# The ternary down projection: maxima with tokens on partitions, weights rounded to integers, and the second rotation half in slots of the early visits

### Which function is being tuned?

```python
def act_quant(x):      # per token
    scale = 127.0 / jnp.clip(jnp.max(jnp.abs(x), axis=-1, keepdims=True), EPS)
    q = jnp.clip(jnp.round(x * scale), -128.0, 127.0) / scale
    ...
def weight_quant(w):   # whole matrix
    scale = jnp.clip(jnp.mean(jnp.abs(w)), EPS)
    q = jnp.clip(jnp.round(w / scale), -1.0, 1.0) * scale
    ...
def h_bitlinear(x, w):
    xq = act_quant(fwht(x))          # x: tokens x 8192 here
    wq = weight_quant(w)             # w: 2048 x 8192 here
    return jnp.einsum('bsh,oh->bso', xq, wq)
...
return h_bitlinear(jax.nn.silu(gate) * up, w_down)
```

### What does the change do?

The maximum: the rotation for it is made with the tokens on the partitions (four matmuls of 128 tokens each, `z8` as the stationary operand), so that one reduce with absolute value, straight from PSUM, gives a column of `maxc`. The rounding: VectorE multiplies into an int16 tile, ScalarE turns that into bf16 in `z8`. The weights: ScalarE scales into int32, VectorE clamps to -1 and 1. TensorE waits for the weights by piece, and for the rounded first half by block: the first visit runs between the blocks of that rounding. The second half has a table of slots, `ROT`, one slot after every four matmuls of visits 1 to 7. `td` has 16 places instead of 14. Loads of `h2t` and stores of the output move from the GpSimd queue to that of SyncE, and a barrier of all engines ahead of the stage is gone.

```diff
+ROT = [[] for _ in range(112)]
+for _u in range(64):
+    ROT[3 * _u // 4].append(("max", _u))
+    ROT[52 + 15 * _u // 16].append(("quant", _u))
+ROT[50].append(("row", 0))
+ROT[52].append(("row", 1))
...
         for k in range(64):
-            self.tensor_h64(e, k, 0)
-        self.tensor_tokmax(e, c, "zrun", "z_max", 64)
+            self.tensor_h64max(e, k, 0)
         self.tensor_tokrow(e, c, "dg2")
         self.tensor_tokrow(e, c, "dg2")
-        for k in range(64):
+
+        for k in range(4):
             self.tensor_h64(e, 64 + k, 0)
...
                 for j in range(64):
-                    if j % 16 == 0:
-                        e.wait_ge(s("q_dd"), 4 * v + j // 16 + 1)
-                    if j % 16 == 8:
-                        e.wait_ge(s("q_da"), 4 * v + j // 16 + 1)
-                    p = (8 * v + j // 8) % 14
+                    if j % 8 == 0:
+                        e.wait_ge(s("q_td"), 8 * v + j // 8 + 1)
+                    if v == 0:
+                        if j < 60:
+                            self.tensor_h64(e, 68 + j, 0)
+                        e.wait_ge(s("zq"), j + 1)
+                    p = (8 * v + j // 8) % 16
...
-                    if v < EARLY and j % 4 == 3:
...
+                    if 1 <= v < EARLY and j % 4 == 3:
+                        for kind, u in ROT[16 * (v - 1) + j // 4]:
+                            if kind == "max":
+                                self.tensor_h64max(e, 128 + u, 512)
+                            elif kind == "quant":
+                                self.tensor_h64(e, 192 + u, 512)
+                            else:
+                                self.tensor_tokrow(e, c, "dg2")
...
+    def tensor_h64max(self, e, u, n0):
+
+        b, s, pb = self.b, self.s, self.pb
+        tb, q = divmod(u % 64, 16)
+        self.tensor_h64bank(e, u)
+        for k in range(4):
+            o = (4 * q + k) * T + n0 + tb * 128
+            x = e.matmul(pb[u % 4][:, k * 128:(k + 1) * 128], b["z8"][:, o:o + 128], b["h64d"], start=True, stop=True)
+        x.then_inc(s("h64_mm"), 1)
...
     def vector_zmax(self, e, ni, k):
-        b, s = self.b, self.s
-        a = 64 * ni + k
-        if k == 0:
-            e.memset(b["zrun"], 0.0)
-            e.drain()
-        e.wait_ge(s("z_abs"), a + 1)
-        e.tensor_tensor(b["zrun"], b["zrun"], b[f"za{a % 3}"], OP.max).then_inc(s("z_max"), 1)
-        e.drain()
+
+        b, s = self.b, self.s
+        u = 128 * ni + k
+        e.wait_ge(s("h64_mm"), u + 1)
+        e.tensor_reduce(b["maxc"][:, 64 * ni + k:64 * ni + k + 1], self.pb[u % 4][:, 0:512], AX.X, OP.max,
+                        apply_absolute_value=True).then_inc(s("z_mx"), 1)
...
-    def vector_zquant(self, e, ni, k):
-        b, s = self.b, self.s
+    def vector_zpr(self, e, ni, k):
+
+        b, s = self.b, self.s
+        a = 64 * ni + k
         u = 128 * ni + 64 + k
-        tmp, o = b[f"qt{k % 2}"], k * T + 512 * ni
         e.wait_ge(s("h64_mm"), u + 1)
-        e.tensor_tensor(tmp, self.pb[u % 4][:, 0:512], b[f"zbc{ni}"], OP.mult).then_inc(s("z_pr"), 1)
-        e.drain()
-        e.tensor_scalar(b["z8"][:, o:o + 512], tmp, MAGIC, MAGIC, OP.add, OP.subtract).then_inc(s("zq"), 1)
+        if a >= 2:
+            e.wait_ge(s("zq"), a - 1)
+        e.tensor_tensor(b[f"qt{a % 2}"], self.pb[u % 4][:, 0:512], b[f"zbc{ni}"], OP.mult).then_inc(s("z_pr"), 1)
 
     def vector_td(self, e, i):
 
         b, s = self.b, self.s
-        w = b[f"fdw{i % 4}"]
-        e.wait_ge(s(f"tw_ld{i % 4}"), 16 * (64 + i // 4 + 1))
-        if i % 2:
-            e.tensor_scalar(w, w, b["abc3"][:, 9:10], b["abc3"][:, 8:9], OP.max, OP.min).then_inc(s("q_cl"), 1)
-            return
-        if i >= 14:
-            e.wait_ge(s("t_d"), i - 13)
-        e.tensor_scalar(b["sgn7"], w, b["abc3"][:, 5:6], None, OP.is_lt)
-        e.drain()
-        e.scalar_tensor_tensor(b["td"][:, (i % 14) * 1024:(i % 14 + 1) * 1024], w, b["abc3"][:, 2:3],
-                               b["sgn7"], OP.is_gt, OP.subtract).then_inc(s("q_dd"), 1)
-        e.drain()
+        e.wait_ge(s("q_dr"), i + 1)
+        if i >= 16:
+            e.wait_ge(s("t_d"), i - 15)
+        e.tensor_scalar(b["td"][:, (i % 16) * 1024:(i % 16 + 1) * 1024], b[f"fdw{i % 4}"].bitcast(I32),
+                        -1.0, 1.0, OP.max, OP.min).then_inc(s("q_td"), 1)
...
-    def scalar_zabs(self, e, a):
...
+    def scalar_zq(self, e, a):
+
+        b, s = self.b, self.s
+        o = (a % 64) * T + 512 * (a // 64)
+        e.wait_ge(s("z_pr"), a + 1)
+        e.activation(b["z8"][:, o:o + 512], b[f"qt{a % 2}"], AF.Identity).then_inc(s("zq"), 1)
 
     def scalar_td(self, e, i):
 
         b, s = self.b, self.s
         w = b[f"fdw{i % 4}"]
-        e.wait_ge(s("q_cl"), (i + 1) // 2)
-        e.activation(w, w, AF.Identity, bias=b["magic"][:, 0:1], scale=b["abc3"][:, 10:11])
-        e.drain()
-        if i >= 14:
-            e.wait_ge(s("t_d"), i - 13)
-        e.activation(b["td"][:, (i % 14) * 1024:(i % 14 + 1) * 1024], w, AF.Identity,
-                     bias=b["magic"][:, 1:2]).then_inc(s("q_da"), 1)
+        e.wait_ge(s(f"tw_ld{i % 4}"), 16 * (64 + i // 4 + 1))
+        e.activation(w.bitcast(I32), w, AF.Identity, scale=b["abc3"][:, 10:11]).then_inc(s("q_dr"), 1)
```

More of the change, by code:

```diff
@@ L10 @@
 I32 = mybir.dt.int32
+I16 = mybir.dt.int16
 AF = mybir.ActivationFunctionType
@@ L147 @@
     ("z8", 49, 128, 64 * T, BF16),
-    ("td", 0, 128, 14 * 1024, BF16),
-    ("za0", 28, 128, 512, F32), ("za1", 30, 128, 512, F32),
-    ("za2", 195, 128, 512, F32),
+    ("td", 0, 128, 16 * 1024, BF16),
+    ("maxc", 32, 128, 128, F32),
+    ("qt0", 36, 128, 512, I16), ("qt1", 37, 128, 512, I16),
+    ("dg2", 38, 128, 512, F32),
+    ("zbc0", 40, 128, 512, F32), ("zbc1", 42, 128, 512, F32),
+    ("ebc0", 44, 128, 512, F32), ("ebc1", 46, 128, 512, F32),
     ("fdw0", 177, 128, 1024, F32), ("fdw1", 181, 128, 1024, F32),
     ("fdw2", 185, 128, 1024, F32), ("fdw3", 189, 128, 1024, F32),
[L154 to L160, removed]
+        ("h2t0", 197, 128, 512, F32), ("h2t1", 199, 128, 512, F32),
     ("tmp7", 201, 128, 512, F32),
@@ L267, in sync_program, with group, down_io, sync_h2 @@
             e.dma_start(out=b[f"wt{i % 4}"], in_=h["fgT" if q < 2 else "fuT"][m, :, (q % 2) * 1024:(q % 2 + 1) * 1024]).then_inc(s(f"tw_ld{i % 4}"), 16)
-        self.bar(e, c)
+        io = self.down_io()
         for i in range(8 * len(VISITS)):
             m, q = VISITS[i // 8][0], i % 8
-            if i >= 4:
-                e.wait_ge(s("q_dd" if i % 2 == 0 else "q_da"), (i - 4) // 2 + 1)
+            if i < 4:
+                e.wait_ge(s("q_w"), 253 + i)
+            else:
+                e.wait_ge(s("q_td"), i - 3)
             e.dma_start(out=b[f"fdw{i % 4}"], in_=h["fdT"][m, :, q * 1024:(q + 1) * 1024]).then_inc(s(f"tw_ld{i % 4}"), 16)
-        self.bar(e, c)
+            if i == 4:
+                e.wait_ge(s("z_st1"), 16 * 64)
+                e.wait_ge(s("ev_g"), 128)
+                self.sync_h2(e, 0)
+                self.sync_h2(e, 1)
+            while io and io[0][0] <= i:
+                self.sync_down(e, io.pop(0))
+        while io:
+            self.sync_down(e, io.pop(0))
+        for k in range(2):
+            e.wait_ge(s(f"out_st{k}"), 16 * 16)
+        self.bar(e, c)
+    def group(self, i):
+        m, n = [(m, n) for m, ns in VISITS for n in ns][i]
+        return m, 512 * n
+    def down_io(self):
+        io, g = [], 0
+        for v, (m, ns) in enumerate(VISITS):
+            for k in range(len(ns)):
+                p = 8 * v + 17 if k == len(ns) - 1 else 8 * v + 13
+                io.append((p, 0, g))
+                if g + 2 < 32:
+                    io.append((p + 4, 1, g + 2))
+                g += 1
+        return sorted(io)
+    def sync_h2(self, e, g):
+        m, n0 = self.group(g)
+        e.dma_start(out=self.b[f"h2t{g % 2}"], in_=self.h["sch2"][m * 128:(m + 1) * 128, n0:n0 + 512]).then_inc(self.s(f"h2_ld{g % 2}"), 16)
+    def sync_down(self, e, x):
+        s = self.s
+        _, kind, g = x
+        if kind:
+            e.wait_ge(s(f"out_st{g % 2}"), 16 * (g // 2))
+            self.sync_h2(e, g)
+        else:
+            m, n0 = self.group(g)
+            e.wait_ge(s("d_out"), g + 1)
+            e.dma_start(out=self.h["outT"][m * 128:(m + 1) * 128, n0:n0 + 512], in_=self.b[f"h2t{g % 2}"]).then_inc(s(f"out_st{g % 2}"), 16)
     def p0_src(self, j):
@@ L365, in gpsimd_program @@
         self.bar(e, c)
[L367 to L387, removed]
     def gpsimd_mixer(self, e):
@@ L516, in tensor_program @@
         for k in range(64):
-            self.tensor_h64(e, k, 0)
-        self.tensor_tokmax(e, c, "zrun", "z_max", 64)
+            self.tensor_h64max(e, k, 0)
         self.tensor_tokrow(e, c, "dg2")
         self.tensor_tokrow(e, c, "dg2")
-        for k in range(64):
+        for k in range(4):
             self.tensor_h64(e, 64 + k, 0)
-        e.wait_ge(s("zq"), 64)
-        g = u = 0
+        g = 0
```

(103 more changed lines are left out.)

### What did one profiled run look like?

The page is one execution under the profiler, slowest core; times in us unless marked ns, Lnnn a source line. Parts: engine busy times, 40 slices in busy tenths (PEclk is TensorE's granted clock), DMA queues, the critical chain, the costliest instruction groups (busy, mean ns, idle before and its releaser), DMA issues.

```text
span 4288.7 us, 50832 instructions; the slowest of 8 cores (4259.7 to 4288.7 us)
## 1 busy us (share of the span) xinstructions
PE 3890.6 (91%) x17396; PEld 1696.4 (40%) x17396; DVE 1748.9 (41%) x2482; ACT 1512.2 (35%) x2192; POOL 405.0 (9%) x533
## 2 busy tenths in 40 slices
PE   7869999998999999999999779999999964657998
PEld 3334433343444444444444334444444421223443
DVE  4887424443111011011111663333333348678555
ACT  2323222313333342342333124444444441433334
POOL 0131111500000000000000000100101000000000
PEclk9979985999999999999999889999999975889999
DMA  7122420148999998998996118889999931445566
GB/s 176 64 64 52 76 50 1 43 106 214 253 244 224 230 239 215 230 240 219 227 228 180 46 39 166 163 172 161 171 160 174 161 60 38 118 121 185 191 206 217
DMA packets 195066, 656.42 MB, mean 153 GB/s; under 512 B 27176, under 2 KB 27496, under 8 KB 194624
## 3 DMA queue, kind: packets, MB, share of 16 engines
q1 hardware_dynamic: 144896, 488.70, 40.1%
q0 software_dynamic: 49920, 164.48, 24.5%
HBM read 740.66 MB, written 25.17 MB: 179 GB/s over the span
## 4 chain that ended last, share of the span: by engine, by line
PE 79%; DVE 9%; DVEq 4%; DMA 3%; issue 3%; ACT 2%; POOLq 0%; ACTq 0%; SPq 0%; POOL 0%
PE pb L637 21%; PE pb L492 19%; PE pb L504 10%; PE pb L741 7%; PE pb L538 7%; PE pb L583 3%; PE pb L926 2%; DVEq L1231 2%; DVE zrun L1200 2%; DMA wu<-wuT 2%; DVE td L1246 1%; PE pb L714 1%; PE pb L711 1%; PE pb L910 1%; PE pb L843 1%
## 5 line engine op out<-in xcount | busy, mean ns | idle before, releaser
L538 PE MATMUL pb<-z,td 128*128 128x512 bf16 x2048 | 494.6, 396 | 19.0 <-DVE tmp L1260 14.5
L492 PE MATMUL pb<-rms,wg 128*128 128x512 bf16 x2048 | 473.1, 385 | 20.8 <-DMA wu<-wuT 13.9
L637 PE MATMUL pb<-xq,tqg 128*128 128x512 bf16 x2048 | 466.0, 381 | 15.1 <-DVE xq L1146 15.1
L1581 ACT ACTIVATE p0w<-p0w 128x1024 f32<-128x1024 f32 x384 | 402.0, 1050 | 177.1 <-DMA p0w<-fgT 77.5
L492 PE MATMUL pb<-rms,wu 128*128 128x512 bf16 x2048 | 462.9, 379 | 0.0
L637 PE MATMUL pb<-xq,tqu 128*128 128x512 bf16 x2048 | 462.9, 379 | 0.0
L504 PE MATMUL pb<-g,wd 128*128 128x512 bf16 x2048 | 445.0, 379 | 0.0
L967 DVE TENSOR_TENSOR g<-stile,pb 128x512 bf16<-128x512 bf16 x128 | 88.0, 687 | 801.6 <-ACT stile L1521 801.6
L538 PEld LDWEIGHTS pb<-z,td 128*128 128x128 bf16 x2048 | 206.7, 101 | 277.3 <-issue 62.5
L492 PEld LDWEIGHTS pb<-rms,wg 128*128 128x128 bf16 x2048 | 202.0, 99 | 272.9 <-issue 40.2
L637 PEld LDWEIGHTS pb<-xq,tqg 128*128 128x128 bf16 x2048 | 201.1, 98 | 259.5 <-issue 20.1
(11 more groups left out here) (243 smaller groups left out, 4047.9 us busy)
## 6 DMA issues: line engine op xcount, KB each, us to landing
fdw<-fdT SPq DMA_DIRECT2D x192, 512.0 KB, 4.7
p0w<-fgT SPq DMA_DIRECT2D x128, 512.0 KB, 16.4
p0w<-fuT SPq DMA_DIRECT2D x128, 512.0 KB, 9.2
p0w<-fdT SPq DMA_DIRECT2D x128, 512.0 KB, 8.8
wt<-fgT SPq DMA_DIRECT2D x128, 512.0 KB, 7.2
wt<-fuT SPq DMA_DIRECT2D x128, 512.0 KB, 8.4
wg<-wgT POOLq DMA_DIRECT2D x64, 512.0 KB, 6.6
wu<-wuT POOLq DMA_DIRECT2D x64, 512.0 KB, 10.0
```

What stands on the lines that cost most here:

```text
L492: i = e.matmul(pb[p + 4 * ni][:, 0:512], b[f"{w}{m % 2}"][:, j * 128:(j + 1) * 128], b["rms2"][:, j * T + n0:j * T + n0 + 512], start=(j = ...
L538: i = e.matmul(pb[4 + g % 2][:, 0:512], b["td"][:, p * 1024 + (j % 8) * 128:p * 1024 + (j % 8) * 128 + 128], b["z8"][:, j * T + n * 512:j ...
L637: i = e.matmul(pb[wi + 2 * ni][:, 0:512], b[f"{tq}{m % 2}"][:, j * 128:(j + 1) * 128], b["xq"][:, j * T + n0:j * T + n0 + 512], start=(j = ...
L1581: e.activation(w, w, AF.Abs, accum_out=col).then_inc(s("p0_act"), 1)
```

### How long did it take before?

| | |
|---|---|
| time, median of three runs | 4,288.67 us |
| span of the profiled execution, slowest core | 4,288.7 us |
| time of the profiled execution | 4,290.25 us |
| TensorE (PE) busy | 3,890.6 us, 91% |
| VectorE (DVE) busy | 1,748.9 us, 41% |
| ScalarE (ACT) busy | 1,512.2 us, 35% |
| down matmuls (L538) | 494.6 us, 2,048 of them |
| second rotation matmuls (L661) | 128.0 us, 256 of them |

### What was predicted before the run?

The last 800 us were taken as bound by TensorE only at the end, with VectorE busiest or nearly so before. Savings of 9 + 22 + 135 + 6 = 172 us gave 4,117 us, range 4,075 to 4,170 us.

### Faster or slower?

Run time went down by 2.8%.

The changed kernel is faster: the ratio of its time to that of the kernel before is 0.9724, with a 95% interval of 0.9706 to 0.9743.

What follows compares the result with a forecast made beforehand.

Steps and rivals of the forecast that it cites:

- visits 1 to 7 in 164 us: Early visits: three with maxima at about 25 us, four with rounding at 21.5, 3 for scales; 299.5 us before for eight.
- none of these waits for another on its own engine: Rotation and early visits: the new reduces, products, roundings and weight pieces do not wait for another on their own engine.
- Maxima and scales in 59 us: First rotation half: 64 x 0.75 + 11 = 59 us instead of 68.5.
- Rounding with the first visit in 58 us: First half's rounding: 64 x 0.8 + 9 pieces x 0.7 = 58 us instead of 80.5, first visit inside.
- The remainder: Rest after the early visits: bound by TensorE, at its end by weight transfers; from 351.7 to about 346 us.
- The rival: First half and early visits: four PSUM banks, two integer buffers interlock queues; about 600 against 448.5 us, time 4,430; slower: 0.02.

### Why was the prediction wrong?

The forecast was 4,117 us, in a range of 4,075 to 4,170 us; the changed kernel took 4,171 and 4,173 us. The direction was right, the gain about 118 instead of 172 us. That the time came as near to the range as it did is in part luck: one stretch was 69 us longer than forecast, while two others together were 14 us shorter.

**Main cause of the measured outcome.** The gain comes mainly from the first half's maxima, rounding and first visit, where VectorE was the limit: in the kernel before, its running maxima followed one another every 0.86 us with 0.16 us between them, and in the rounding it was busy for 73.7 of 80.5 us. From the first maximum matmul to TensorE's first matmul of visit 1 the kernel before needed 179.3 us, the changed one 102.8 us: 76.5 of the 119.6 us between the two profiled spans. One reduce from PSUM stands in place of an absolute value and a running maximum, the rounding runs on ScalarE beside the next product, the first visit runs inside the rounding, and a weight piece costs VectorE one clamp. Put back one at a time into the changed kernel, the old maximum made this stretch 19.5 us longer, the rounding on VectorE 23.0 us, the first visit behind the rounding 15.1 us and the old weight path 11.4 us, together 69 of the 76.5 us. The whole kernel lost more by three of them (the old weight path about 240 us, the old maximum about 84 us, the rounding on VectorE about 76 us, but the first visit 15 us), because each of the three also lengthens a circle that the change itself made in visits 1 to 7.

**The step that failed: visits 1 to 7 in 164 us, by the sum of the busiest engine and a little for coupling.** They took 232.8 us, 69 us more. The forecast took it that "none of these waits for another on its own engine". That was wrong: VectorE's clamp of the next weight piece is queued behind the reduce or product of the slot just filled, whose matmul TensorE makes at the end of the running piece. TensorE waited for that clamp 56 times, 93.4 us in all, and VectorE for TensorE for as long. With only the clamp queued ahead of the slots the kernel took 4,121 to 4,127 us; with ScalarE's scaling queued ahead as well it took 4,073 to 4,083 us, and visits 1 to 7 took 143.0 us. So what the engines have to do fits into less than the 164 us forecast; the order kept that out of reach. The Trainium skill, "TensorE: Matmul & The Clock Gate", section "Architectural detail: the array is 16× 32×32, not 1× 128×128", says that ScalarE and VectorE take their instructions strictly first in, first out; the traces agree, since the same instructions in another order took 87.5 us less in the profiled spans (4,081.6 against 4,169.1 us), and 89.8 us less in these visits.

The kernel before didn't have this circle. It prepared the pieces of one visit during the visit before it, eight pieces ahead, and its down matmuls waited for no weight piece; the changed kernel's pieces are one ahead. It had other waits: in its visits 1 to 7 TensorE waited 48.2 us for ScalarE's absolute value and 37.2 us for VectorE's product ahead of rotation matmuls. The changed kernel has none of these and 93.4 us at the weight pieces in their place, while VectorE's busy time fell from 190.3 of 257.4 to 133.0 of 232.6 us. So seven visits gained only 25 us. With the old weight path put back, at a lead of one piece, the kernel took 4,407 to 4,428 us, 3% more than the kernel before with the same path at a lead of eight; that fits. A lead of eight pieces with the new weight path was not tried.

**Maxima and scales in 59 us, at 0.75 us a unit.** Mis-sized: 48.9 us. The reduces ran back to back, 64 of them in 38.36 us, 0.60 us each, since nothing held them and each overlapped its neighbour by some 0.08 us. The Trainium skill, "VectorE: DVE Perf Modes", section "Rules for kernel authors", calls the reduce VectorE's slowest operation and says to consider restructuring where it is on a hot path. The traces differ: from PSUM at this size it took 0.683 us, no more than the product's 0.688 us, and with it the maxima and scales fell from 68.5 to 48.9 us.

**Rounding with the first visit in 58 us.** Right: 54.5 us. Two products and two roundings take 1.51 us (pairs of products start at 3,532.24 and 3,533.75 us), and the first visit's matmuls find room between them.

**The remainder falls from 351.7 to 346 us.** Nearly right: 349.6 us. Counted from TensorE's first matmul of visit 8 it fell further, from 363.5 to 350.4 us. Its end is limited by the weight transfers, as forecast: from 4,050 to 4,150 us the DMA engines are busy at a share of 0.96.

**The earlier start was not forecast.** TensorE begins the maxima 5.2 us earlier, directly behind the last store of `z8`. That this comes from the barrier that is gone is not shown: in the profiles of the changed kernel and of the six kernels made from it, which are the same up to there, the maxima begin anywhere from 3,473 to 3,486 us on the cores read.

**The rival, a kernel slower than before through interlocked queues,** named the right kind of mechanism, but not the place. The queues did interlock, and about 90 us were lost to it. What held them was not the four PSUM banks or the two integer buffers (VectorE waited only 1.8 us for the latter in visits 1 to 7, and TensorE's rotation matmuls waited for no bank) but the place of the weight pieces in VectorE's and ScalarE's queues. Every stretch still gained.

### What carries over to other kernels?

Where several engines with in-order queues share a loop, sum the engines and then follow one item around: if an engine's queue holds the input of the next round behind a result of this round, the round costs the sum of the chain, not the busiest engine. Make the next round's input first and the results of this round after it, on every engine of the circle: moving the order on one of two engines gave 47 us, on both about 94 us. In such a circle every operation of the chain counts in full, also on an engine that idles for much of the time: the old weight path, put back, cost 114 us more of waiting in seven visits. A longer look-ahead should open the circle as well; no run here shows it.

### What did the runs show of the hardware?

The granted clock made the circles more expensive than their chains. In visits 1 to 7 of the changed kernel TensorE paused about 1.6 us ahead of each piece (93.4 us in 56 pauses), the mean clock was 0.98 of 2.4 GHz, and the matmuls were busy for 139.3 us. With the old weight path it paused 3.6 us on average (207.3 us in 57 pauses), the mean clock was 0.68, 311 of 449 down matmuls were busy for 0.63 us instead of 0.38 us, which is the level of 1.2 GHz, and as many matmuls in all were busy for 235.4 us. With the old maximum the three visits that hold it ran at a mean clock of 0.75, with the rounding on VectorE visits 4 to 7 at 0.69. In all three the waits grew by about what was expected, and the work at the lower clock came on top.

The last visits run into the transfers. From 4,050 to 4,150 us of the changed kernel the DMA engines are busy at a share of 0.96 and move 293 GB/s, with TensorE busy at 0.92:

```profile
4050.00:4150.00 100.00, 91.60 (x415) 39.17 (x413) 40.95 (x60) 56.27 (x49) 0.00 (x0) 1.00 0.96 293
```

A visit takes about 16.2 us there (4,107.8 to 4,124.0 us between two scalings) against 13.8 us where TensorE alone sets the pace.
